# Mixture-of-experts stage: gathers in the order of tiles, places on GpSimd, table weights copied by ScalarE

## What was changed

For a table tile ScalarE copies the gate and up weights (128 x 512) to one of two fixed places, `held`, and TensorE uses them as the stationary operand, as it does for a fixed tile; the transpose of the hidden values and its copy go, and the pipeline has one step less. GpSimd computes the row of each result for all experts, as a key that falls with the row; VectorE takes the largest four keys of a token, so a token's rows come in the order of the tiles, and TensorE turns them so that each of the 64 gathers gets a count of tiles of its own. The shares are computed partly on GpSimd. The gathers are issued in the order of a written table of counts (`through`), one wait for each, and the adds after the loop go by groups that follow this order.

```diff
+        xn_flat = xn[:].rearrange("p n d -> p (n d)")
+        held = [W[:, 0, 0:2 * C * I], xn_flat[:, (NT - 2) * D:NT * D]]
...
+        SURE, EARLY = 2, 9
+        through = [[22, 28, 31, 32]] * 4 + [[30, 48, 57, 58]] * 4 + [[48, 57, 58, 61]] + [[56, 66, 76, 78]] * 4 + [[70, 75, 79, 80]] * 3
+        GATHERS = sorted(((t, k) for t in range(NT) for k in range(K)), key=lambda tk: (0 if tk[0] < SURE else through[tk[0]][tk[1]], tk))
+        REUSED = (NT - SURE) * K
+        assert len(yg) >= REUSED
+        first_places = [n for n, (t, k) in enumerate(GATHERS) if t < SURE]
+        place_of = {tk: n if n < REUSED else first_places[n - REUSED] for n, tk in enumerate(GATHERS)}
+
+        ADDED = [[0], [1], [2, 3], [4, 5], [6, 7, 8]]
+        add_order = [[(t, k) for k in range(K) for t in tiles] for tiles in ADDED] + [[(t, k) for t in range(EARLY, NT)] for k in range(K)]
+        add_group = {tk: n for n, group in enumerate(add_order) for tk in group}
+        add_place = {tk: n for n, tk in enumerate(tk for group in add_order for tk in group)}
...
-        ROUTE_STEPS, ROUTE_SLOTS, NAMED_AT = 12, 16, 18
-        LAGS = 7
+        ROUTE_STEPS, ROUTE_SLOTS, NAMED_AT, Y_AT = 12, 16, 20, 32
+        LAGS = 6
...
-                if j < FIXED:
-                    for half in range(2):
-                        for c in range(C):
-                            start = (2 * c + half) * I
-                            ins = nc.tensor.matmul(gate_up_bank(j)[:, half * P:(half + 1) * P], weights_of(j, start, start + I),
-                                                   xgT[:, j % NXT, c, :], start=(c == 0), stop=(c == C - 1))
-                else:
+                if j >= FIXED:
+                    pe.wait_ge(t_held, j - FIXED + 1)
+                for half in range(2):
                     for c in range(C):
-                        ins = nc.tensor.matmul(gate_up_bank(j)[:, 0:2 * I], xgT[:, j % NXT, c, :],
-                                               weights_of(j, c * 2 * I, (c + 1) * 2 * I), start=(c == 0), stop=(c == C - 1))
+                        start = (2 * c + half) * I
+                        w = weights_of(j, start, start + I) if j < FIXED else held[j % 2][:, start:start + I]
+                        ins = nc.tensor.matmul(gate_up_bank(j)[:, half * P:(half + 1) * P], w, xgT[:, j % NXT, c, :],
+                                               start=(c == 0), stop=(c == C - 1))
                 ins.then_inc(t_gu, 1)
-
-            def turn_hidden(j):
-                if j >= FIXED:
-                    pe.wait_ge(t_hid, j + 1)
-                    pe.wait_ge(t_hcopy, turned_until(j - 1))
-                    nc.tensor.transpose(bank(4 + j % 2)[:, 0:P], hid[:, j % R, :], ident[:]).then_inc(t_hturn, 1)
 
             def down(j):
                 pe.wait_ge(t_hid, j + 1)
-                pe.wait_ge(t_hcopy, turned_until(j + 1))
                 pe.wait_ge(t_out, tiles_until(j - 1, "expert"))
                 pe.wait_ge(t_shared, tiles_until(j - 1, "shared"))
-                turned_rows = hid[:, j % R, :] if j < FIXED else hidT[:, j % R, :]
...
-                nc.tensor.matmul(bank(6 + j % 2)[:, 0:D], turned_rows, weights_of(j, 2 * C * I, FE),
...
-                for lag, part in ((0, turn_rows), (5, turn_hidden), (2, gate_up), (1, name_expert), (6, down)):
+                for lag, part in ((0, turn_rows), (2, gate_up), (1, name_expert), (5, down)):
...
+            yield from s.upto(Y_AT)
+            pe.wait_ge(y_row, 1)
+            pe.wait_ge(expert_out, 1)
+            nc.tensor.transpose(post_bank[0:NT * K, 0:P], y_f, ident[:]).then_inc(y_turned, 1)
+            yield from s.upto(Y_AT + 3)
+            pe.wait_ge(need_max, 1)
+            nc.tensor.matmul(post_bank[0:1, P:P + NT * K], need_col[:], ident[0:NT * K, 0:NT * K],
+                             start=True, stop=True).then_inc(need_mm, 1)
...
+            nc.vector.tensor_tensor(delta, edge, last_start, ALU.subtract).then_inc(places_out, 1)
...
-            yield from vector_places()
...
-            vstep(nc.vector.tensor_tensor(rank_of, key0[:].unsqueeze(1).broadcast_to([P, NT, E]), keys[:], ALU.subtract))
-            yield
-            yield from vector_rows(row_of, rank_of, behind)
-            vstep(nc.vector.tensor_tensor(behind, rank_of, edge.unsqueeze(1).broadcast_to([P, NT, E]), ALU.is_ge))
...
-            vstep(nc.vector.tensor_tensor(moved, pick, row_of.unsqueeze(2).broadcast_to(over_k), ALU.mult))
...
+            yield from s.upto(Y_AT + 5)
+            dve.wait_ge(need_mm, 1)
+            nc.vector.tensor_copy(need_i[:], post_bank[0:1, P:P + NT * K]).then_inc(need_out, 1)
+            yield from vector_shares(s)
+
+        def vector_places(s):
+
+            dve.wait_ge(row_keys_out, 1)
+            for t in range(NT):
+                ins = nc.vector.max(top_keys[:, t, :], row_key[:, t, :])
+                if t % 4 == 3:
+                    vstep(ins)
+                    yield from s.upto(s.n + 1)
+            vstep(nc.vector.tensor_scalar(y_f.rearrange("p (n k) -> p n k", n=NT), top_k, -1.0, ROWS, ALU.mult, ALU.add))
+            nc.vector.tensor_copy(y_i, y_f).then_inc(y_row, 1)
+            yield from s.upto(s.n + 1)
+
+        def vector_needs():
+            dve.wait_ge(y_turned, 1)
+            vstep(nc.vector.tensor_reduce(need_col[:], post_bank[0:NT * K, 0:P], AX.X, ALU.max))
+            vstep(nc.vector.tensor_scalar(need_col[:], need_col[:], float(P), 1.0 / P, ALU.add, ALU.mult))
+            vstep(nc.vector.tensor_scalar(need_col[:], need_col[:], 0.5 - 0.5 / P, ROUND, ALU.subtract, ALU.add))
+            nc.vector.tensor_scalar(need_col[:], need_col[:], ROUND, None, ALU.subtract).then_inc(need_max, 1)
...
-            def hidden_copy(j):
-                if j >= FIXED:
-                    dve.wait_ge(t_hturn, turned_until(j + 1))
-                    dve.wait_ge(t_down, j - R + 1)
-                    nc.vector.tensor_copy(hidT[:, j % R, :], bank(4 + j % 2)[:, 0:P]).then_inc(t_hcopy, 1)
...
+            def add_rows(n):
+
+                for t, k in add_order[n]:
+                    dve.wait_ge(yg_in[n], 16 * len(add_order[n]))
+                    dve.wait_ge(t_shared, t + 1)
+                    dve.wait_ge(row_added, max([0] + [at + 1 for (u, _), at in add_place.items() if u == t and at < add_place[t, k]]))
+                    nc.vector.scalar_tensor_tensor(out=x_sb[:, t, :], in0=yg[place_of[t, k]], scalar=share[:, t, k:k + 1],
+                                                   in1=x_sb[:, t, :], op0=ALU.mult, op1=ALU.add).then_inc(row_added, 1)
...
+            sure_at = {NT + min(E * (t + 1) + 8, NTILE) + LAGS: t for t in range(SURE)}
...
-                add_rows([t, t + 1])
+                    add_rows(sure_at[i])
+            for n in range(SURE, len(add_order)):
+                add_rows(n)
...
+            def hold_weights(j):
+                kind, g = TILES[j]
+                if j >= FIXED:
+                    act.wait_ge(t_down, NT)
+                    act.wait_ge(t_copy, NT)
+                    act.wait_ge(rows_st, 16 * NT * K)
+                    act.wait_ge(expert_out, 1)
+                    act.wait_ge(t_gu, j - 1)
+                    e = nc.scalar.value_load(expert_i[0:1, g:g + 1], min_val=1, max_val=E)
+                    nc.scalar.copy(held[j % 2], W[:, bass.ds(e, 1), 0:2 * C * I].rearrange("p o f -> p (o f)")).then_inc(t_held, 1)
...
-                for lag, part in ((0, copy_rows), (2, gate), (6, out)):
+                for lag, part in ((0, hold_weights), (0, copy_rows), (2, gate), (5, out)):
...
+            pool.wait_ge(places_out, 1)
...
+            pstep(nc.gpsimd.tensor_tensor(rank_of, for_all(key0[:]), keys[:], ALU.subtract))
+            pstep(nc.gpsimd.tensor_scalar(row_key, rank_of, float(P), None, ALU.is_ge))
...
+            pstep(nc.gpsimd.tensor_scalar(row_key, row_key, -1.0, ROWS, ALU.mult, ALU.add))
+            pstep(nc.gpsimd.tensor_tensor(weight, score_e[:], mask[:], ALU.mult))
+            nc.gpsimd.tensor_tensor(row_key, row_key, mask[:], ALU.mult).then_inc(row_keys_out, 1)
+            pool.wait_ge(pick_out, 1)
+            pstep(nc.gpsimd.tensor_tensor(weight, weight, total.unsqueeze(2).broadcast_to(over_n), ALU.mult))
+            nc.gpsimd.tensor_tensor(moved, pick, weight.unsqueeze(2).broadcast_to(over_k), ALU.mult).then_inc(moved_out, 1)
+            pool.wait_ge(moved_out, 1)
             pool.wait_ge(y_row, 1)
...
+            for n, (t, k) in enumerate(GATHERS):
+                m = t * K + k
+                if n >= REUSED:
                     pool.wait_ge(row_added, SURE * K)
-                tiles_needed = nc.gpsimd.value_load(need_i[0:1, t:t + 1], min_val=1, max_val=NTILE)
+                tiles_needed = nc.gpsimd.value_load(need_i[0:1, m:m + 1], min_val=1, max_val=NTILE)
                 nc.gpsimd.wait_ge(y_landed, tiles_needed)
                 nc.gpsimd.sem_inc(y_ready, 1)
                 del tiles_needed
-                pool.wait_ge(y_ready, t + 1)
```

(159 more changed lines are left out.)

21 lines of the change are left out of this document (7 added, 14 removed).

## The computation

```python
def _clamped_swiglu(x, wg, wu, wd):
    g = jnp.clip(x @ wg.T, -ALPHA, ALPHA)
    u = jnp.clip(x @ wu.T, -ALPHA, ALPHA)
    return jax.nn.silu(g) * u @ wd.T
...
_, idx = jax.lax.top_k(scores + expert_bias, K)
topv = jnp.take_along_axis(scores, idx, axis=1)
topv = topv / (topv.sum(axis=-1, keepdims=True) + 1e-20)
probs = jnp.zeros((T, E), flat.dtype).at[jnp.arange(T)[:, None], idx].set(topv)
...
out, _ = jax.lax.scan(body, jnp.zeros_like(flat), (gate_w, up_w, down_w, probs.T))
out = out + _clamped_swiglu(flat, shared_gate_w, shared_up_w, shared_down_w)
```

## The kernel as it stood

| | |
|---|---|
| median time | 1151.88 us (1149.80 to 1153.46) |
| profiled execution, time | 1155.14 us |
| profiled execution, span | 1153.1 us |
| TensorE busy | 964.5 us (84%) |
| VectorE busy | 976.0 us (85%) |
| ScalarE busy | 776.0 us (67%) |
| GpSimd busy | 609.3 us (53%) |
| mean granted TensorE clock | 0.932 of full speed |

### Profiler output for the unedited kernel

The page is one execution under the profiler, slowest core; times in us unless marked ns, Lnnn a source line. Parts: engine busy times, 40 slices in busy tenths (PEclk is TensorE's granted clock), DMA queues, the critical chain, the costliest instruction groups (busy, mean ns, idle before and its releaser), DMA issues.

```text
span 1153.1 us, 25785 instructions
## 1 busy us (share of the span) xinstructions
PE 964.5 (84%) x8864; PEld 575.9 (50%) x8864; DVE 976.0 (85%) x2143; ACT 776.0 (67%) x1443; POOL 609.3 (53%) x956
## 2 busy tenths in 40 slices
PE   5837899999999979888999789898798599989950
PEld 3412454554544444444544445454454489768840
DVE  6858899999999989988999899898797588986783
ACT  1336798898888868787898778786798135435530
POOL 4642355454554766576554865676848230023665
PEclk9958999999999989998999999898999699999985
DMA  5713998999979879797998969697779535455863
GB/s 183 127 38 69 167 190 148 204 188 169 192 140 181 156 124 169 146 190 150 193 158 154 168 117 167 131 183 127 141 144 178 206 105 165 134 168 177 241 183 114
DMA packets 501035, 181.18 MB, mean 157 GB/s; under 512 B 458279, under 2 KB 491303, under 8 KB 500906
## 3 DMA queue, kind: packets, MB, share of 16 engines
q1 hardware_dynamic: 493128, 160.36, 70.8%
q0 software_dynamic: 6144, 16.79, 5.0%
q10 hardware_dynamic: 1634, 2.39, 0.6%
HBM read 39.10 MB, written 27.13 MB: 57 GB/s over the span
## 4 chain that ended last, share of the span: by engine, by line
DVE 36%; PE 30%; POOL 13%; issue 11%; ACT 4%; DMA 4%; SPq 1%; POOLq 0%; ACTq 0%; DVEq 0%
DVE hmax L856 25%; PE banks L512 12%; PE banks L682 3%; PE banks L698 3%; PE banks L678 3%; ACT words L1292 3%; POOL pU L1459 3%; DMA pT<-words 2%; PE banks L652 2%; DVE sq L755 1%; PE banks L473 1%; POOL x_rows L1550 1%; POOL w L1505 1%; POOL score_e L1594 1%; DVE xn L902 1%
## 5 line engine op out<-in xcount | busy, mean ns | idle before, releaser
L1292 ACT ACTIVATE words<-banks,nbias,sq 128x1024 uint8<-128x1024 f32 x512 | 616.2, 1206 | 145.0 <-PE banks L512 121.6
L856 DVE TENSOR_REDUCE hmax<-banks 128x1 f32<-128x512 f32 x1024 | 654.6, 684 | 56.6 <-PE banks L512 50.4
L512 PE MATMUL banks<-arena,qT 128*128 128x512 bf16 x2048 | 581.7, 396 | 96.7 <-DVE hmax L856 65.7
L512 PEld LDWEIGHTS banks<-arena,qT 128*128 128x128 bf16 x2048 | 166.0, 99 | 339.7 <-DVE hmax L856 231.4
L1459 POOL CAST pU<-pT 128x1024 bf16<-128x1024 uint8 x256 | 265.2, 1039 | 69.2 <-DMA pT<-words 33.7
L1452 POOL TENSOR_TENSOR nb_t<-umax,sq 128x2 f32<-128x2 f32 x128 | 25.1, 196 | 231.2 <-DVE umax L861 216.5
L536 PE MATMUL banks<-arena,pT 128*128 128x16 bf16 x2048 | 115.2, 170 | 2.5 <-DMA pT<-words 2.4
L536 PEld LDWEIGHTS banks<-arena,pT 128*128 128x128 f16 x2048 | 107.3, 96 | 14.2 <-issue 7.5
L546 PEld LDWEIGHTS banks<-arena,pU 128*128 128x128 bf16 x2048 | 90.0, 97 | 42.9 <-issue 7.1
L538 PE MATMUL banks<-v_corr,minus_offset 128*128 128x16 f16 x1024 | 101.2, 169 | 0.0
L1347 ACT ACTIVATE words<-words 128x128 f32<-128x128 f32 x111 | 34.4, 310 | 97.6 <-DVE words L1172 97.3
(11 more groups left out here) (295 smaller groups left out, 1100.7 us busy)
## 6 DMA issues: line engine op xcount, KB each, us to landing
arena<-in_experts SPq DMA_DIRECT2D x33, 384.0 KB, 4.5
pT<-x_rows SPq DMA_DIRECT2D x95, 128.0 KB
y_rows<-pU SPq DMA_DIRECT2D x95, 128.0 KB, 2.7
pT<-words SPq DMA_TRANSPOSE x256, 3.8
x_rows<-zero_rows SPq DMA_DIRECT2D x16, 256.0 KB, 3.5
xn<-in_ctxT ACTq DMA_DIRECT2D x4, 512.0 KB, 7.4
out_y<-x_sb SPq DMA_DIRECT2D x16, 128.0 KB, 1.8
x_sb<-in_x SPq DMA_DIRECT2D x1, 1920.0 KB, 14.9
```

The lines of the kernel that those rows point to most:

```text
L512: return nc.tensor.matmul(out, qT[:, t % QR, h, :], kT[:, h // 2, k0:k0 + 512], start=True, stop=True)
L856: nc.vector.tensor_reduce(hmax[:, u % MR, m:m + 1], bank(j % 2), AX.X, ALU.max).then_inc(max_out, 1)
L1292: nc.scalar.activation(out, banks[:, b0:b0 + 2, :].rearrange("p m (n o) -> p (m n) o", o=1), ACT.Exp, bias=nbias[:, u % MR:u % MR + 1], sc ...
```

## Measured

New time over old: 0.9943, so faster.

The changed kernel takes 1145.54 us (median; 1145.29 to 1146.83) against 1151.88 us: a ratio of 0.9943, 95% interval 0.9921 to 0.9965. It is 6.3 us faster, where 21 us were forecast. The profiled execution took 1146.83 us with a span of 1145.5 us.

A forecast was written before the change was run, and what follows sets the result against it. In the expert stage TensorE with the copies around it, VectorE and, after the loop, GpSimd limit in turn. Loop end 1103 + adds 22.6 + waits 4 + store 2.3 = 1132 us of span, about 1131 us as time; range 1116 to 1147.

The forecast's parts named there:

- the tail: After the tile loop: roughly ten gathers left, not 28; adds 22.6 us, waits 4 us and store 2.3 us.
- The places on GpSimd: In the tile loop: moving the computation of the places to GpSimd returns about 4 us of VectorE's time.
- The table tiles: In the tile loop: ScalarE needs 1.7 us a tile, so 63 table tiles cost about 4 us more.
- Earlier gathers and smoother traffic: In the tile loop: the earlier first gathers and smoother traffic return about 6 us.
- The shorter pipeline: In the tile loop: the pipeline with one step less returns 2 us.
- a register read on ScalarE: Table tiles: if serial and long, 2.1 us a tile, 30 us more in the loop, about 1157 us; slower: chance 0.09.

## Afterwards

### Why the prediction was right in its direction and wrong in its size

The main cause of the small gain: the tail became 14.4 us shorter, but the work moved to GpSimd holds VectorE up and gives most of that back. Between the clips of tiles 19 and 28 the change took the loop from 12.59 to 22.24 us, while GpSimd ran its 16 operations on 128x512. With these operations put back on VectorE the stretch took 17.72 us and the kernel 1138.64 us; with 16 more of them on GpSimd, which nobody waits for, the next 13 tiles went from 19.42 to 27.35 us and the kernel took 1152.25 us.

- **The places on GpSimd.** Said: moving them returns about 4 us of VectorE's time. Measured over tiles 19 to 53, where they are computed: 57.76 us before, 65.99 us after, a loss of 8.2 us. This is the step that failed, and with 12 us it is most of the 15 us by which the loop ended later than forecast (1118.24 us, not 1103). The forecast counted the time that VectorE's own operations would free and set nothing against GpSimd's time. But in tiles 19 to 28 VectorE's multiplies of two SBUF operands went from 0.28 us to 0.75 us in the median, up to 1.25 us, next to operations of GpSimd of 1.3 to 1.5 us, and at tile 49 one took 4.13 us next to an operation of GpSimd of 4.09 us. VectorE's 102 operations for the tiles themselves summed to 33.9 us before and to 46.9 us after, between clips 19 and 53. The Trainium skill (SBUF — State Buffer, Who interferes with whom) states that GpSimd uses VectorE's second port pair, so that an operation of VectorE with two SBUF inputs waits for a GpSimd operation that reads SBUF, and one with at most one such input, outside the two-port modes, does not. The trace agrees as far as GpSimd's operations on two operands go: VectorE's multiply ended about 0.15 us after them, and the clip from PSUM stayed at 0.42 us. Next to GpSimd's operations on one operand, 1.5 us long, the multiply took 0.66 us and ended first; why is open.
- **The table tiles.** Said: 1.7 us a tile with ScalarE's copy and its register read as the limit, so 4 us lost over 63 tiles and not gained. Measured: 1.70 us a tile between clips 67 and 97, 1.64 us before, and over clips 67 to 110 a loss of 1.1 us. The pace was right; the reason was incomplete. With ScalarE reading no register 18 tiles in a row ran at 1.55 us, until TensorE waited for rows, and the loop was no shorter; with SyncE reading none the tiles took 1.60 us and the loop was 3.8 us shorter. So SyncE's queue, at 1.65 us for a load and a store, held the tiles, just above ScalarE's 1.60 us. Before the change its stores already started 1.66 us apart, beside a TensorE that was busy for all 45 us from 1045 to 1090 us.
- **Earlier gathers and smoother traffic, 6 us.** Measured between clips 53 and 67: 3.3 us less. That earlier gathers gave it is not shown: VectorE's work there beside the tiles' own also fell, from 13.7 to 4.2 us (hidden copies and products of the places). The wait for the first gathers stayed: 6.59 us at tile 61, where before 6.01 us stood at tile 67, since VectorE's adds were also placed six tiles earlier. With the adds back at their old distance that step took 1.67 us, but the loop only gained 2.7 us, of which the tail lost 1.3.
- **The shorter pipeline, 2 us.** Measured: 0.9 us, from the last clip to the first add after the loop.
- **The tail.** Said: about ten gathers left after the loop, and 22.6 us of adds + 4 of waits + 2.3 of the store = 28.9 us. Measured: five gathers and 27.26 us, against 41.65 us before. The 56 adds, at 0.40 us, run with one gap of 2.61 us for the last gather. That the order of the gathers carries this was shown by undoing it and leaving the adds' groups as they were: 16 gathers were left, the tail took 39.9 us and the kernel 1157.10 us.
- **Noise.** 2.8 us of the later loop stand ahead of the first expert tile, where the change does nothing.

So the forecast of a gain rested on the right stage and mechanism, the tail; the error is mainly the price of idle GpSimd time. The one way to lose that it named, a register read on ScalarE that makes a table tile take 2.1 us, did not come. That 1145.54 us lies inside the stated 1116 to 1147 us owes more to the width of the range than to its terms: the loop was 15 us later than the sum had it.

### What to carry to other kernels

Idle time of GpSimd beside a busy VectorE is not free: before moving elementwise work there, look whether VectorE's operations in that stretch read two SBUF operands (one that goes from SBUF to SBUF with a single operand was held here too), and count GpSimd's time against them. Ordering the waits of late gathers by when their inputs land, with a count of its own for each, shortens a tail that waits for them. When one queue of a balanced pipeline is relieved, look at the next: here ScalarE, TensorE and SyncE's register-addressed transfers lay between 1.55 and 1.65 us a tile.

### What the runs showed of the hardware

The hold works both ways. When VectorE adds 128x256 rows without a break, two to four gathers still start, and then one stands until the adds pause: 13.95 us in the changed kernel, 9.20 us before, 14.34 us with the places on VectorE, 8.39 us in the order of the token tiles. In all eight kernels it ended about 0.8 us after the last add ahead of the pause; that the adds hold it is read from this, no run took them away. The other way round gathers, at 1.25 us each, did not slow VectorE: its multiply kept 0.28 us between 1040 and 1050 us while GpSimd gathered. The Trainium skill (SBUF — State Buffer, SBUF: two separate sides) describes transfers issued from GpSimd's queue that starve while VectorE runs an operation in a two-port mode. Here it was operations with two SBUF tensors beside which a gather stood. Why the first few pass was not tried.
